# A fifth tile in the dense form, and the order of VectorE's work within a dense tile

### Which function is being tuned?

```python
def _pk(x, Wq_pk, pk_keys):                       # 8 heads, 64 keys per side
    q = (x @ Wq_pk).reshape(b, n, P, HEADS, DIM_KEY).transpose(2, 0, 1, 3, 4)
    sim = jnp.einsum('pbnhd,pkhd->pbnhk', q, pk_keys)
    scores, idx = jax.lax.top_k(sim, 16)
    index = idx[0][..., :, None] + 64 * idx[1][..., None, :]
    score = scores[0][..., :, None] + scores[1][..., None, :]
    final_scores, pk_idx = jax.lax.top_k(score.reshape(b, n, 8, 256), 16)
    return softmax(final_scores), take_along_axis(index.reshape(...), pk_idx)

k = einsum('bnhk,bnhkd->bnhd', kv_scores, keys_table[ind])     # 4096 rows a head
v = einsum('bnhk,bnhkd->bnhd', kv_scores, values_table[ind])
sim = where(causal, einsum('bihd,bjhd->bhij', q, k), neg)
out = einsum('bhij,bjhd->bhid', softmax(sim), v) @ Wo
h = layernorm(h + out)
```

### Which lines change?

Tile 27 becomes the first dense tile (`J0` is 27), so the attention of tile 26 runs in the first dense tile, and the separate attention of tile 26 and sums of tile 27 ahead of the dense part are dropped. The lists of the first dense tile are made inside the last recurrence, in FB instead of RB, and the buffers that would lie over the recurrence's own are moved. In a dense tile, candidates and row numbers of the next tile stand in front of the softmax; softmax, portions, both row sums and the finish come from step 20 on; `weave` may do several masks at once. TensorE's and ScalarE's attention stages go from steps 19 to 22 to steps 26 to 29, and the pack of the next tile from step 28 to 20.

```diff
-J0 = BP - 4
+J0 = BP - 5
...
+        wide_at[0] = max(wide_at[0], 19200 + 8704)
+        raw, hs4 = wb(512), [wb(64) for _ in range(4)]
...
             chunk(CH - 1, plan(CH - 1), TC * CH - 6, False)
-            attend((J0 - 2, 0), (J0, 0, 0, CH))
-            heads(J0 - 1, 1)
             dense()
...
-                        if q == 28:
+                        if q == 20:
                             pe.wait_ge(s["fr_qe"], nxt + 1)
-                            pe.wait_ge(s["av_e"], g)
                             pack(nxt)
...
-                    for m, stage in ((19, weights_t), (20, values), (21, out_t), (22, out_proj)):
+                    if q == 27 and nxt < BP:
+                        pe.wait_ge(s["st_e"], n + 2)
+                    for m, stage in ((26, weights_t), (27, values), (28, out_t), (29, out_proj)):
...
-                        if q == 25:
+                        if q == 20:
                             weigh(nxt, nxt % 2)
-                        if q == 28:
                             pack(nxt)
...
-                    for m, stage in ((4, keys), (14, powers), (19, weights_t), (20, values), (21, out_t), (29, root)):
+                    for m, stage in ((4, keys), (24, powers), (26, weights_t), (27, values), (28, out_t), (31, root)):
...
-                    front_b(tile + 1, 1)
+                    if isinstance(tile, int) and tile + 1 == J0:
+                        wide_lists(J0)
+                    else:
+                        front_b(tile + 1, 1)
...
-                due[0] += us
-                if due[0] >= PACE:
+                due[0] = min(due[0] + us, 3 * PACE)
+                while due[0] >= PACE and woven[0] < cap[0]:
                     due[0] -= PACE
-                    if woven[0] < cap[0]:
-                        mask(woven[0])
+                    mask(woven[0])
...
-                    upto((i - J0 + 1) * STEPS + 30)
+                    upto((i - J0 + 2) * STEPS)
                     held(dve, "rst", i + 1)
...
                     if g + 1 < BP:
+                        cap[0] = t0 + 20
                         wide_ranks(g + 1)
-                    upto(t0 + 7)
+                        wide_candidates(g + 1)
+                        cap[0] = t0 + 22
+                        wide_rows(g + 1)
+                    upto(t0 + 20)
+                    cap[0] = t0 + 24
                     softmax(g - 1)
-                    upto(t0 + 17)
-                    cap[0] = t0 + 21
+                    upto(t0 + 25)
+                    cap[0] = t0 + 27
                     portions(g - 1)
+                    cap[0] = t0 + 30
                     row_sum(n, 0)
-                    if g + 1 < BP:
-                        cap[0] = t0 + 27
-                        wide_candidates(g + 1)
-                        cap[0] = t0 + 30
-                        row_sum(n, 1)
-                        upto(t0 + 22)
-                        held(dve, "av_p", g)
-                        wide_rows(g + 1)
-                    else:
-                        cap[0] = t0 + 30
-                        row_sum(n, 1)
-                    upto(t0 + 25)
-                    cap[0] = t0 + 30
+                    row_sum(n, 1)
+                    upto(t0 + 30)
                     finish(g - 1, 1 - k)
```

More of the change, by code:

```diff
@@ L239, in vision_tower @@
         EB, DG = [wb(512) for _ in range(3)], [wb(1024) for _ in range(2)]
-        KV2, simT, hs4 = [wb(1024) for _ in range(2)], [wb(512) for _ in range(2)], [wb(64) for _ in range(4)]
-        raw, zero, shift = wb(512), wb(128), wb(1)
+        KV2, simT = [wb(1024) for _ in range(2)], [wb(512) for _ in range(2)]
+        zero, shift = wb(128), wb(1)
+        wide_at[0] = max(wide_at[0], 19200 + 8704)
+        raw, hs4 = wb(512), [wb(64) for _ in range(4)]
         S17, C17, gap, grow, rz, t17 = wb(64), wb(32), wb(2 * WH), wb(2 * WH), wb(2 * H), wb(2 * WH)
@@ L249, in kvs_of @@
         def kvs_of(i, k):
-            return KV2[k] if isinstance(i, int) and i >= J0 - 1 else KVs
+            return KV2[k] if isinstance(i, int) and i >= J0 else KVs
         names = """const xload wld fxp fxq fxf fxs fxst swp swe cff prodd cfd base_d eload xcl s0f s0e s_rdy pinit
@@ L1165, in dense @@
                 act.wait_ge(s["dcon"], 2)
+                act.wait_ge(s["h1ok"], CH)
                 weigh(J0, J0 % 2)
@@ L1179, in dense @@
                         if q == 0:
+                            if nxt - 4 >= J0:
+                                act.wait_ge(s["res_d"], nxt - 2)
                             take(nxt, nxt % 2, nxt - (BP - TC), CH)
@@ L1496, in heads @@
                     head_sum(i, k, h)
-                if isinstance(i, int) and i + 1 == J0:
-                    wide_lists(J0)
-                else:
-                    front_b(i + 1, 1 - k)
+                front_b(i + 1, 1 - k)
                 for h in range(4, H):
@@ L1578, in _ @@
             S17v, C17v = S17.rearrange("p (r k) -> p r k", r=2 * WH), C17.rearrange("p (r k) -> p r k", r=WH)
-            payw = pay_r.rearrange("p (h c) -> p h c", h=GH)
+            places = lambda f: (FB[2][:, 0:GH * NC], FB[1][:, 128:128 + GH * TOPK]) if f == J0 else (pay_r, pos_r)
             def ranks(values, best_, index, listed, rest, after):
@@ L1610, in wide_candidates @@
                 k = f % 2
+                payw = places(f)[0].rearrange("p (h c) -> p h c", h=GH)
                 V.tensor_copy(Ifv[:, 0:GH], Iv[:, 0:GH])
@@ L1623, in wide_candidates @@
                 ranks(candv, Vv, posv, [*range(GH)], [*range(GH, H)], C17v)
-                V.tensor_copy(pos_r, posu[:, 0:GH * TOPK])
+                V.tensor_copy(places(f)[1], posu[:, 0:GH * TOPK])
                 chain(V.tensor_copy(best, Vv[:, :, 0]), 0.5)
@@ L1641, in wide_rows @@
                 k = f % 2
+                payw = places(f)[0].rearrange("p (h c) -> p h c", h=GH)
                 eqv = eq.rearrange("p (g c) -> p g c", c=NC)
                 e4 = eq.rearrange("p (h k c) -> p h k c", h=GH, k=TOPK)
-                chain(V.tensor_tensor(eqv, pos_r.unsqueeze(2).to_broadcast([128, 64, NC]), iota.unsqueeze(1).to_broadcast([128, 64, NC]), ALU.is_equal), 3.5)
+                chain(V.tensor_tensor(eqv, places(f)[1].unsqueeze(2).to_broadcast([128, 64, NC]), iota.unsqueeze(1).to_broadcast([128, 64, NC]), ALU.is_equal), 3.5)
                 chain(V.tensor_tensor(e4, e4, payw.unsqueeze(2).to_broadcast([128, GH, TOPK, NC]), ALU.mult), 3.5)
@@ L1770, in _ @@
             tile(0, 0)
-            with pool.Fori(0, J0 // 2 - 1) as ii:
+            with pool.Fori(0, (J0 - 1) // 2) as ii:
                 for k in range(2):
                     tile(2 * ii + k + 1, 1 - k)
-            tile(J0 - 1, 1)
             for n in range(ND):
```

### Where does the old version spend its time?

One profiled execution on the slowest core, in us unless ns is written; L12 is line 12 of the kernel. 1 busy time (PEld: TensorE's weight loads), 2 busy tenths in 40 slices (PEclk: granted clock), 3 DMA queues, 4 the chain that ended last, 5 costly groups with the idle time before them and its releaser, 6 DMA issues.

```text
span 5626.6 us, 79062 instructions
## 1 busy us (share of the span) xinstructions
PE 3963.7 (70%) x27010; PEld 3349.3 (60%) x27010; DVE 3399.3 (60%) x8726; ACT 1837.4 (33%) x4530; POOL 3655.8 (65%) x3846
## 2 busy tenths in 40 slices
PE   7886988567776887657776877658776786721787
PEld 6775766556665676546664766546665576610565
DVE  0003746577655666575668766576667765586774
ACT  3332334123332343223332333223332333200433
POOL 0000767757777477777777777777777777777554
PEclk8887888678787888777877888778787788755998
DMA  3221333333324233333333233334333233232111
GB/s 111 64 63 53 110 110 114 105 95 110 105 77 150 67 110 99 102 108 110 114 113 105 68 109 114 105 104 115 114 110 105 65 112 112 75 126 53 42 42 31
DMA packets 292406, 534.02 MB, mean 95 GB/s; under 512 B 158448, under 2 KB 217728, under 8 KB 284080
## 3 DMA queue, kind: packets, MB, share of 16 engines
q0 software_dynamic: 122880, 251.90, 17.5%
q1 hardware_dynamic: 169136, 277.09, 15.1%
HBM read 475.61 MB, written 53.10 MB: 94 GB/s over the span
## 4 chain that ended last, share of the span: by engine, by line
POOL 38%; PE 22%; issue 17%; DVE 17%; DMA 3%; ACT 2%; SPq 0%; DVEq 0%; POOLq 0%; ACTq 0%
POOL arena L1768 38%; PE bank L472 3%; PE bank L541 3%; PE bank L499 3%; DVE arena L1487 2%; ACT arena L868 2%; PE bank L572 2%; PE bank L770 2%; PE bank L587 1%; PE bank L781 1%; DVE arena L1489 1%; DMA arena<-in_kvtab,arena 1%; DVE arena L1372 1%; DVE arena L1381 1%; DVE arena L1375 1%
## 5 line engine op out<-in xcount | busy, mean ns | idle before, releaser
L1768 POOL DMA_INDIRECT arena<-in_kvtab,arena x3584 | 3413.5, 952 | 1768.0 <-issue 1088.5
L868 ACT ACTIVATE arena<-bank 128x512 f32<-128x512 f32 (+12 forms) x3652 | 1388.9, 418 | 2965.4 <-PE bank L472 774.0
L1487 DVE TENSOR_TENSOR arena<-arena,bank 128x2048 f32<-128x2048 f32 x224 | 511.0, 2281 | 604.6 <-DMA arena<-in_kvtab,arena 595.3
L472 PE MATMUL bank<-arena 128*64 128x48 f32 x9216 | 815.6, 272 | 47.8 <-ACT arena L868 39.4
L472 PEld LDWEIGHTS bank<-arena 128*64 128x64 f32 x9216 | 798.0, 167 | 85.3 <-issue 84.7
L1489 DVE TENSOR_REDUCE arena<-arena 128x128 f32<-128x2048 f32 x224 | 820.6, 3663 | 33.0 <-DVE arena L1487 0.5
L541 PE MATMUL bank<-arena 96*128 96x256 f32 x2048 | 516.7, 401 | 50.6 <-DVE arena L1250 36.5
L541 PEld LDWEIGHTS bank<-arena 96*128 96x128 f32 x2048 | 394.8, 200 | 120.6 <-DVE arena L1250 30.0
L868 ACT ACTIVATE arena<-arena 128x128 f32<-128x128 f32 (+6 forms) x468 | 267.1, 606 | 578.6 <-DVE arena L1275 406.5
L587 PE MATMUL bank<-arena 128*128 128x48 f32 x3072 | 428.3, 309 | 0.0
L587 PEld LDWEIGHTS bank<-arena 128*128 128x128 f32 x3072 | 426.3, 227 | 0.0
(11 more groups left out here) (220 smaller groups left out, 4773.0 us busy)
## 6 DMA issues: line engine op xcount, KB each, us to landing
arena<-in_fwt SPq DMA_DIRECT2D x32, 4608.0 KB
arena<-in_kvtab,arena POOLq DMA_INDIRECT x3840
modes_mixed<-arena SPq DMA_DIRECT2D x192, 192.0 KB
arena<-modes_mixed SPq DMA_DIRECT2D x96, 384.0 KB
modes_relu<-arena SPq DMA_DIRECT2D x48, 288.0 KB, 2.6
arena<-modes_relu SPq DMA_DIRECT2D x48, 288.0 KB
arena<-in_kvwide SPq DMA_DIRECT2D x4, 2048.0 KB, 17.6
arena<-in_w1bd SPq DMA_DIRECT2D x32, 128.0 KB
```

What stands on the lines that cost most here:

```text
L472: last = mm(mixed[64 * g:64 * g + 64, k2, :, y:y + 3], Wv[:, (4 * f + k) * K2 + y, :], Sv[:, 4 * f + k, :, :, y].unsqueeze(2).to_broadcast ...
L868: return A_(o, i, f, **kw)
L1487: V.tensor_tensor(kv3, kv3, w[:, h, :].unsqueeze(2).to_broadcast([128, TOPK, 128]), ALU.mult).then_inc(s["bch"], 1)
L1768: nc.gpsimd.indirect_dma_start(KV[:, (h % 4) * 2048 + j * 128:(h % 4) * 2048 + j * 128 + 128], None, T["kvtab"], bass.IndirectOffsetOnAxis ...
```

### How fast was the old version?

| | |
|---|---|
| time, median of 3 | 5639.66 us (5637.46 to 5646.35) |
| profiled execution, its own time | 5628.46 us |
| its span | 5626.6 us |
| granted TensorE clock, mean | 0.79 |
| TensorE busy | 3963.7 us (70%) |
| VectorE busy | 3399.3 us (60%) |
| ScalarE busy | 1837.4 us (33%) |
| GpSimd busy | 3655.8 us (65%) |
| chain that ended last | GpSimd 38%, TensorE 22%, issue 17%, VectorE 17% |
| sparse gathers (L1768) | 3584, mean 952 ns busy |
| dense tiles' gathers (L1787) | 256, mean 944 ns busy |
| loads of the dense tables (`in_kvwide`) | 4 of 2048 KB, 17.6 us from issue to landing |

### What was expected?

The sparse part was taken as bound by GpSimd's gathers, the dense part by the lockstep of TensorE, ScalarE and VectorE. From 5639.7 us, less 33 (fifth dense tile) and 24 (order in a tile): 5583 us, range 5558 to 5617.

### Faster or slower?

Faster: a run takes 0.53% less time than it did.

The changed kernel takes 5611.69 us (median of 5, 5604.06 to 5617.14) against 5643.47 us for the kernel before (5637.46 to 5646.35): a ratio of 0.9947, 95% interval 0.9933 to 0.9960. It is 0.5% faster, 32 us, where 57 us were forecast. The profiled execution took 5604.06 us, with a span of 5602.2 us.

The account below looks back on a forecast made before the run.

Parts of the forecast that it names:

- What binds where: Sparse part: GpSimd at 1.25 us a gather, 160 us a tile; dense part: lockstep of three engines, 105 us a full tile.
- The tail behind the last mask: End of the kernel, 5590.6 to 5626.6 us before the change: claimed to stay as it was.
- The fifth tile: Tile 27 made dense: dense loop starts 138 us earlier, for one more full tile of 105 us; 33 us gained.
- The start: First dense tile: last table asked for at 5040.82 us, landing 17.6 us later at 5058.5; first collection at about 5059.
- The order in a tile: Dense tiles: evening VectorE's work saves 6 of the 20 us TensorE idles in each of four full tiles, 24 us.
- The way to the other side: Dense tiles: crowded attention makes full tiles 117 us, losing 54 against 33 gained, 5661 us; slower by over 0.2%: 0.05.

### Why the forecast had the sign right and half of the size

The kernel got 32 us faster, from 5643 to 5612 us. The main cause is the fifth dense tile: with it alone, and the old order within a tile, the kernel takes 5589.8 us against 5641.3, 51 us less (ratio 0.9909). The new order within a dense tile takes about 21 of them back, because it left VectorE standing 7.2 us in each full tile behind a square root of ScalarE. With that root moved back from step 31 to step 29, where it was before, the changed kernel takes 5577.4 us (ratio 0.9889). That the 5612 us still fell within the forecast's 5558 to 5617 is luck: the fifth tile gave 18 us more than forecast, and the order within a tile 45 us less.

**What binds where.** Said: the sparse part goes at GpSimd's pace of 1.25 us a gather and 160 us a tile, the dense part at the lockstep of TensorE, ScalarE and VectorE at 105 us. This held. Tile 27's sparse period went, and the first mask moved from 5196.8 to 5056.4 us. In the waits of a full dense tile no gather appears. The tail behind the last mask, said to stay, is 36.0 us before and after.

**The fifth tile: said 33 us (138 for the earlier start, less 105 for the tile); it is 51.** Two sizes were off. The start was taken to wait 17.6 us for the last dense table, the page's median of four loads, three of which are issued together. The last one, alone, took 8.7 us in the kernel before and about 8 in the changed one, and the first masks do not need it, so the first mask stands 6 us behind the recurrence instead of 18. Before it stood 156.1 behind (5196.8 less 5040.7), so the start is 150 us earlier in the same count. And five tiles in the old order span 490.8 us of masks against 393.8 for four, 97 more instead of 105, as a full tile took 102.8 us. 150 less 97 is 53; the measured time says 51.

**The order in a tile: said 24 us less, 6 in each full tile; it is 21 us more.** This is the step that failed, and with the wrong sign. The reasoning was that TensorE idles 20 us in a full tile and that evening out VectorE's work would give back a third of it. The runs show two things in its place. First, the new order makes a wait that the forecast did not look for. The finish of a layer norm has a round trip to ScalarE in it, and the change moved ScalarE's root behind the first two exponentials of the next tile, and VectorE's reciprocal, which waits for it, behind the last mask. VectorE takes up its instructions in the order of the program here, so the next tile's first mask, whose exponential was ready at 5372.7, stood behind the reciprocal until 5378.2. With the root back at step 29 the wait is gone, a full tile falls from 109.2 to 102.4 us, and all masks together span 485.5 us instead of 509.8. Second, even without that wait the new order is hardly better than the old: 485.5 us against 490.8, 5 us in five tiles where 24 were forecast (in time the two are 12 us apart, 5577.4 against 5589.8, with intervals that overlap). The idle time that was to be given back is still there: TensorE waits 18.6 us for masks in a full tile of the kernel before, 22.8 in the changed one, and 19.6 in either order with five tiles once the root is at step 29. From the ranking to the softmax VectorE has next to no gap (none over 0.6 us between 31 and 77 us of a full tile of the changed kernel), so masks among that work can only come earlier or later; when they were spread there, TensorE's longest stop fell from 12.1 to 5.7 us and the tile stayed at 109 us. VectorE is busy for 75 of 102 to 103 us in either order. With the root at step 29 it idles 28 us of a full tile, 21 of them ahead of masks whose exponential was not ready, mostly in the first steps; in the old order with five tiles that sum is 20. What sets the length of those first steps was not tested.

**The way to the other side: said that attention crowded into steps 20 to 31 would make a tile 117 us.** A full tile did get longer, 109 us instead of 105, but by the root at its end, as the run with the root moved back shows (102.4 us), and not by the crowding.

**What the new order does with four dense tiles.** Alone it measured 5645.5 us against 5641.3, ratio 1.0005 (0.9990 to 1.0020). Its masks span 4 us more than before. With five tiles the two orders are 19 us apart in the traces (509.8 against 490.8). Part of that is one more full tile, and part is that the old order's full tile takes 105 us in the kernel before but 102.8 with five dense tiles; below is what the rows show of that.

**What the traces cannot settle.** The last recurrence ended at 5040.7 us in the profile before, at 5050.4 in that of the changed kernel, and the four experiments' profiles show 5046 to 5056 (by the issue of the last table), although the code up to the last chunk does the same. That is 10 us of the comparison of any two traces here, so I took sums from the first mask on, or from the end of the recurrence, and judged totals by the ratios. The profiled execution of the kernel before also took 15 us less than its median (5628.5 against 5643.5).

### What carries over to other kernels?

When work is moved on one engine, follow every round trip that it makes to another engine, and ask what is queued behind the reply: a result of 128 numbers that nobody needs soon can hold up the instruction that everybody waits for. Idle time of one engine is a saving only where the engine it waits for has idle time at the same moment; look at both in the same 20 us before giving any of it a price. And of a load "needed before the loop", ask which step of the loop reads it first.

### What did the runs show of the hardware?

A switch of ScalarE's function table costs 1.28 us and lies in its queue like any instruction: in the changed kernel it stood between an exponential and the root and delayed the root (5375.99 to 5377.28), and with the root moved back it stood ahead of a wait of 4.13 us and cost nothing. The Trainium skill, "ScalarE: Activation LUTs", section "What ACT_TABLE_LOAD costs", gives 1283 ns for the load, which the rows bear out, and 1380 ns for a drain with it; here the load started 0.02 us after the exponential before it ended, and the root 0.01 us after the load, so no such drain shows.

TensorE's clock fell with some of its stops. In the changed kernel a pair of score matmuls took 1.02 us at a granted clock of 1.00, and 2.07 us at 0.50 behind a stop of 5.3 us (from 5369.88), twice as long: the level of 1.2 GHz instead of 2.4. The Trainium skill, "TensorE: Matmul & The Clock Gate", part 1, says that the throttled clock is the default and activity releases it; the rows agree, as the clock was back at 1.00 by 5375.1. The same steps of the same order can fall on either side. Two stretches of 20 us, each from 40 us behind the first mask of its tile, in the kernel before:

```profile
5339.70:5359.70 20.00, 14.37 (x65) 10.29 (x64) 17.44 (x24) 6.62 (x12) 15.10 (x16) 0.83 0.22 55
```

and with the fifth tile alone:

```profile
5194.00:5214.00 20.00, 14.47 (x76) 10.57 (x75) 17.24 (x24) 8.03 (x15) 15.12 (x16) 0.91 0.19 53
```

VectorE has the same work in both. After nearly the same stop in it (2.25 and 2.14 us) the pair of matmuls took 1.87 us in the first (granted clock 0.59 over the 1.4 us from its start) and 1.12 in the second (granted clock 1.00), and these tiles took 104.9 and 103.1 us. That the clock makes the difference of the tiles is not shown, and why it fell in one and not in the other is open.
